# A third pair of PSUM banks for the 1x1 convs of blocks 16 to 24, and for the tail of the last batch

### What is the reference?

```python
# x: (8, 64, 192, 192) f32; per image:
h = afno(group_norm(x)) + x               # 32x32 modes of a 2D FFT, two complex layers
residual = h
feats = gelu(conv1x1(group_norm(h), fe_w, fe_b))
out = sum(gelu(conv1x1(feats, shared_w[s], shared_b[s])) / 2 for s in range(2))
idx, wts = top4(gate(feats.mean(pixels)))         # 4 of 16 experts
for e, g in zip(idx, wts):
    out += gelu(conv1x1(feats, expert_w[e], expert_b[e])) * g
out += residual
```

### What was edited?

A table gives each conv its bank pair: 0, 2 or 4 in rotation in blocks 16 to 24, and from block 16 to the end in the last batch; elsewhere pair 0 or 2 by parity as before. A conv now waits for the gelu that last read its own bank pair. Two waits guard banks 4 and 5: the conv of block 17 waits for the units and the gate's scores of its batch, and the first srows of a batch waits for the last gelu that reads pair 4.

```diff
+FREE_FROM, FREE_TO = 16, 25
+def conv_banks():
+    banks, free, last = [], [], {}
+    for h in range(2 * B * BLOCKS):
+        b, i = divmod(h // 2, BLOCKS)
+        if FREE_FROM <= i < FREE_TO or (b == B - 1 and i >= FREE_FROM):
+            bank = (0, 2, 4)[(h - 2 * (b * BLOCKS + FREE_FROM)) % 3]
+        else:
+            bank = 2 * (h % 2)
+        banks.append(bank)
+        free.append(last.get(bank, -1) + 1)
+        last[bank] = h
+    return banks, free
+BANK_OF, GELUS_BEFORE = conv_banks()
+LAST_THIRD = [max(h for h in range(2 * (b + 1) * BLOCKS) if BANK_OF[h] == 4) for b in range(B)]
...
                 if v == 0:
                     pe.wait_ge(s_gall, (b + 1) * ROUNDS)
+                    if b:
+                        pe.wait_ge(s_gelu, OPEN + LAST_THIRD[b - 1] + 1)
...
-                pe.wait_ge(s_gelu, OPEN + 2 * m + c - 1)
+                h = 2 * m + c
+                if GELUS_BEFORE[h]:
+                    pe.wait_ge(s_gelu, OPEN + GELUS_BEFORE[h])
+                if i == FREE_FROM + 1 and c == 0:
+                    pe.wait_ge(s_h, OPEN + (b + 1) * PAIRS)
+                    pe.wait_ge(s_idx, b + 1)
...
-                        i = mm(ps[to, 2 * c + q, :], w[rows, :], ...)
+                        i = mm(ps[to, BANK_OF[h] + q, :], w[rows, :], ...)
...
-                a(y_buf[m % YBUFS][:, :, c, :], ps[:, 2 * c:2 * c + 2, :], ACT.Gelu, bias=bias)
+                a(y_buf[m % YBUFS][:, :, c, :], ps[:, BANK_OF[2 * m + c]:BANK_OF[2 * m + c] + 2, :], ACT.Gelu, bias=bias)
```

More of the change, by code:

```diff
@@ L623, in conv @@
                         pe.wait_ge(s_wsel[k], (b + 1) * 16)
-                pe.wait_ge(s_gelu, OPEN + 2 * m + c - 1)
+                h = 2 * m + c
[4 more added lines that the diff above has]
+                    pe.wait_ge(s_idx, b + 1)
                 for p, to in enumerate(halves):
                     for q, rows in enumerate(halves):
-                        i = mm(ps[to, 2 * c + q, :], w[rows, :], big_f[rows, v * PAIR + p * BANK:v * PAIR + (p + 1) * BANK], start=True, stop=True)
+                        i = mm(ps[to, BANK_OF[h] + q, :], w[rows, :], big_f[rows, v * PAIR + p * BANK:v * PAIR + (p + 1) * BANK], start=True, stop=True)
                 i.then_inc(s_conv, 1)
@@ L748, in gelu @@
                 act.wait_ge(s_add, OPEN + m - YBUFS + 1)
-                a(y_buf[m % YBUFS][:, :, c, :], ps[:, 2 * c:2 * c + 2, :], ACT.Gelu, bias=bias).then_inc(s_gelu, 1)
+                a(y_buf[m % YBUFS][:, :, c, :], ps[:, BANK_OF[2 * m + c]:BANK_OF[2 * m + c] + 2, :], ACT.Gelu, bias=bias).then_inc(s_gelu, 1)
             for v in range(CHAINED, EARLY):
```

### Where does the old version spend its time?

How to read it: one execution, slowest core, us unless ns; L and a number is a source line. 1 busy time by engine, 2 the same in 40 slices (tenths; PEclk the granted TensorE clock), 3 DMA queues, 4 the chain that set the end, 5 groups by cost and what they waited for, 6 DMA issues and landing times.

```text
span 1626.3 us, 43474 instructions
## 1 busy us (share of the span) xinstructions
PE 1487.1 (91%) x18000; PEld 632.0 (39%) x18000; DVE 1456.5 (90%) x1533; ACT 1294.9 (80%) x1487; POOL 81.9 (5%) x91
## 2 busy tenths in 40 slices
PE   4789999998999999999999999999999999999886
PEld 2344555555533333334334423433343334333211
DVE  3578777776899999999999899989999999999998
ACT  2344554444798999999999989998999999999997
POOL 2000000000010001000000100010001001000100
PEclk9899999999999999999999999999999999999999
DMA  9999999974825671874477257627752782575034
GB/s 202 225 239 238 227 236 238 237 184 124 167 41 148 173 148 32 208 187 75 102 183 189 29 137 202 148 39 184 179 107 65 183 221 34 132 188 151 5 104 129
DMA packets 202956, 245.55 MB, mean 151 GB/s; under 512 B 129800, under 2 KB 131152, under 8 KB 202800
## 3 DMA queue, kind: packets, MB, share of 16 engines
q1 hardware_dynamic: 200064, 236.15, 63.3%
q0 software_dynamic: 2736, 7.15, 1.4%
HBM read 161.46 MB, written 81.79 MB: 150 GB/s over the span
## 4 chain that ended last, share of the span: by engine, by line
PE 51%; ACT 22%; issue 20%; DVE 3%; DMA 2%; SPq 1%; POOL 1%; POOLq 0%; DVEq 0%; ACTq 0%; PEldq 0%
PE ps L627 32%; ACT y_buf L749 19%; PE ps L497 8%; PE ps L509 7%; DMA big_h<-x 1%; SPq L357 1%; PE ps L485 1%; ACT g_all L690 1%; DVE big_h L1010 1%; PE ps L457 1%; ACT big_f L695 1%; DVE g_all L851 0%; PE ps L467 0%; PE ps L536 0%; PE ps L563 0%
## 5 line engine op out<-in xcount | busy, mean ns | idle before, releaser
L749 ACT ACTIVATE y_buf<-ps,w_sel 128x1024 f32<-128x1024 f32 x576 | 621.1, 1113 | 67.5 <-PE ps L627 67.5
L1010 DVE SCALAR_TENSOR_TENSOR big_h<-y_buf,gate,big_h 128x2048 f32<-128x2048 f32 x287 | 664.8, 2348 | 4.5 <-ACT y_buf L749 2.4
L627 PE MATMUL ps<-big_f,w_sel 64*64 64x512 f32 x4608 | 597.6, 606 | 50.7 <-ACT y_buf L749 50.7
L1010 DVE SCALAR_TENSOR_TENSOR big_h<-y_buf,big_h 128x2048 f32<-128x2048 f32 x144 | 326.7, 2287 | 8.5 <-ACT y_buf L749 5.7
L749 ACT ACTIVATE y_buf<-ps,w_cols 128x1024 f32<-128x1024 f32 x288 | 312.6, 1113 | 21.1 <-PE ps L627 20.8
L627 PE MATMUL ps<-big_f,w_sh 64*64 64x512 f32 x2304 | 301.3, 601 | 17.0 <-ACT y_buf L749 16.9
L627 PEld LDWEIGHTS ps<-big_f,w_sel 64*64 64x64 f32 x4608 | 136.0, 132 | 410.0 <-ACT y_buf L749 303.2
L851 DVE CUSTOM_DVE_ANT_0 g_all<-big_h 128x576 f32<-128x576 f32 x256 | 177.8, 754 | 37.6 <-DMA big_h<-x 33.5
L860 DVE SCALAR_TENSOR_TENSOR big_h<-big_h,alpha,ps 128x1024 f32<-128x1024 f32 x144 | 183.6, 1275 | 11.3 <-PE ps L497 11.3
L695 ACT ACTIVATE big_f<-ps,febias 128x1024 f32<-128x1024 f32 x144 | 159.5, 1107 | 13.6 <-PE ps L509 13.6
L457 PE MATMUL ps<-big_h,c_by 64*64 64x384 f32 x1536 | 144.3, 507 | 28.2 <-DMA big_h<-x 27.1
(11 more groups left out here) (142 smaller groups left out, 694.6 us busy)
## 6 DMA issues: line engine op xcount, KB each, us to landing
big_h<-x SPq DMA_DIRECT2D x128, 576.0 KB, 21.5
big_h<-x SPq DMA_DIRECT2D x144, 512.0 KB, 7.5
out<-big_h SPq DMA_DIRECT2D x142, 512.0 KB, 6.0
modes_scratch<-big_f POOLq DMA_DIRECT2D x16, 256.0 KB, 8.3
big_h<-modes_scratch SPq DMA_DIRECT2D x64, 64.0 KB, 3.4
big_h<-modes_scratch SPq DMA_DIRECT2D x112, 32.0 KB, 3.4
modes_scratch<-big_f POOLq DMA_DIRECT2D x16, 128.0 KB, 8.6
w_sel<-p_experts SPq DMA_DIRECT2D x32, 32.5 KB, 1.8
```

Source lines behind the costliest of these rows:

```text
L627: i = mm(ps[to, 2 * c + q, :], w[rows, :], big_f[rows, v * PAIR + p * BANK:v * PAIR + (p + 1) * BANK], start=True, stop=True)
L749: a(y_buf[m % YBUFS][:, :, c, :], ps[:, 2 * c:2 * c + 2, :], ACT.Gelu, bias=bias).then_inc(s_gelu, 1)
L1010: stt(hv, y_buf[m % YBUFS].rearrange("p q j n -> p q (j n)"), 0.5 if i < SBLOCKS else gate[:, k:k + 1], hv, MUL, ADD)\
```

### What were the times without the change?

| what | value |
|---|---|
| measured, three runs | 1628.68, 1637.25, 1637.06 us; median 1637.06 us |
| profiled execution, its own time | 1627.98 us |
| its span | 1626.3 us |
| PE busy | 1487.1 us (91%) |
| DVE busy | 1456.5 us (90%) |
| ACT busy | 1294.9 us (80%) |
| chain that ended last | PE 51%, ACT 22%, issue 20%, DVE 3% |

### What was expected?

DVE was taken as the limit, with the loop of PE and ACT almost matched. Gains of 5 + 1.5 + 3.5 = 10 us from a mean near 1634 us gave a forecast of 1625 us, range 1616 to 1638 us.

### Faster or slower?

The edit saved 1.0% of the run time.

The changed kernel takes 1614.92 us (median of four runs, 1613.97 to 1615.79) against 1634.77 us for the kernel before in the same comparison (1628.68 to 1637.25). The ratio is 0.9896, with a 95% interval of 0.9863 to 0.9929: faster by about 1%. The two profiled executions have spans of 1626.3 and 1614.1 us, 12.2 us apart. About half of the runs of before lie near 1637 us, for a reason in a stage that the change doesn't touch (last experiment); the two traces, which are free of it, are the better measure of what the change does.

The account below looks back on a forecast made before the run.

Parts of the forecast that it names:

- Faster, by about 10 us: Whole kernel: 10 us off a mean near 1634 us; chance 0.49 for faster by over 0.5%.
- DVE as the limit, ACT and PE only just not: Blocks with a third bank pair: DVE's add of 2.352 us almost matches a loop of about 2.33 us a block.
- 5 us from DVE's idle time in the free stretch: Blocks 16 to 24: DVE's own idle time of 0.6 us a stretch is saved, eight times, 5 us.
- 1.5 us in the last batch: Last batch: perhaps 0.05 us a block over 29 blocks, as adds whose input is ready overlap a little.
- 3.5 us, as the lead shortens the gate's waits: Gate: the lead of ACT and PE saves a quarter of 2.1 us of waits, 0.5 us in seven batches.
- The way to a slower kernel: Block 17's waits and gate matmuls: PE out of step, units stalled 1 us a batch, 1643 us; chance of slower 0.05.

Follow-up runs that it names:

- last experiment: The kernel before, unchanged, profiled twice more to see what parts its runs near 1628 us from those near 1637 us: 1629.39 and 1637.03 us.

### Why was the prediction right in its direction and partly wrong in its sum?

**What made the kernel faster.** In the blocks without units, which are the steps that make the next batch's features (blocks 16 to 24 of each batch, here the free stretch), the loop of PE and ACT over two bank pairs was the limit, and not DVE. A conv waited for the gelu two before it, a block took 2.36 us on the mean, and each add started about 0.03 us after its gelu had ended. With three bank pairs ACT runs 14 gelus in 14.14 us, 2.02 us a block, and DVE's adds follow at their own pace of 2.26 us. That pays twice. In the free stretch eight adds take 18.11 us instead of 18.79 us, start to start. And ACT comes out of it with a lead: the gelu of block 25 ends 1.6 us before its add starts, against 0.03 us before. The lead is kept through the units and spent as they end, where ACT was the late one: DVE no longer waits 0.81 us there, and reaches the gate's first step 1.30 us sooner behind its last image. With one wait added that drains ACT's lead to 0.2 us after the free stretch, the first gain stayed (18.10 us), the second was gone, and the kernel took 1622.85 us, against 1614.92 us with the change and 1634.77 us before. Of that loss 1.5 us fell in one batch at a lower clock, by its trace.

**Faster, by about 10 us.** Right in direction. The spans of the two traces differ by 12.2 us. Even so the forecast of 1625 us was 10 us too high, and the measured median lies just below its range of 1616 to 1638 us. The base of the forecast was a mean of three runs, two of them near 1637 us, and the slowest of the changed kernel's four runs took 1615.79 us. In the trace of another run near 1637 us 7.6 us are lost ahead of the first gate, in the Fourier stage, at a granted clock of 0.95 to 0.97. So the medians are 19.9 us apart and the traces 12.2. Of 18 runs of three kernels with the third pair in the free stretch (the changed one, one without it in the tail, one with the lead drained) none lies over 4 us above the fastest of its kernel; of 23 runs of the kernel before 12 do. That is hardly luck of the runs, but why the change should shift it, no run shows.

**DVE as the limit, ACT and PE only just not.** This step missed. It set an add's record of 2.352 us against a loop of 2.33 us, which was the length of a chosen stretch divided by nine. The loop took 2.36 us, and adds whose input is ready start 2.26 us apart, as their records overlap. In the units, too, the loop is the slower of the two: in both traces DVE takes 5.72 us for two blocks with a unit, and ACT 5.77 us for the same. DVE is the limit there only as long as ACT's lead lasts; in the batch shown it shrank from 1.1 to 0.5 us before the change, and from 2.4 to 1.9 us with it.

**5 us from DVE's idle time in the free stretch.** The size was near (0.68 us in each of seven batches, 4.8 us), the mechanism was off. DVE's idle time there went only from 0.5 to 0.3 us. What shrank is the time from one add to the next, as above, and the profile shows most of that as busy.

**1.5 us in the last batch.** Right: 35 adds took 81.20 us, the loop's 2.32 us a block, and take 79.66 us. But the third pair isn't needed to the end for it. With it in blocks 16 to 24 alone the 35 adds took 79.66 us too, and the kernel 1615.76 us.

**3.5 us, as the lead shortens the gate's waits.** This step failed. The gate's waits for ACT and PE are 16.8 us before and 17.8 us after. The lead is spent just ahead of the gate, in blocks 6 to 10 of the batch: DVE's idle time before shared adds fell from 8.5 to 1.6 us. And it was sized too small: of the 10.97 us from the first to the last gate the free stretch makes 4.8 us, so the lead brings 6.2 us, 0.9 us a batch and not 0.5. In the three quickest of the first six batches it is 1.1 us: gate to gate 149.0 us in the changed kernel, against 150.1 us with the lead drained. In the others DVE's new waits for loads of x (1.6 us in all) and its longer ones for PE in the gate (1.9 us in all) take part of it back.

**The way to a slower kernel.** A slower kernel was possible if PE, running ahead, reached block 17's new waits and the gate's small matmuls out of step and stalled the units, 1 us a batch. It did not come; of it the trace shows only those 1.9 us in the gate. The two waits that guard banks 4 and 5 cost nothing that the trace shows: PE reaches block 17 after the gate's choice, and the first image of the units follows DVE's eight adds without a gap. The Trainium skill, "PSUM — Partial Sum Buffer", section "PSUM bank collisions raise a hardware error", asks that PSUM be guarded with semaphores by bank and quadrant, or by bank in the simple form. These waits go by bank; no run here shows what happens without them.

### What carries over to other kernels?

When two engines are matched within a few per cent, busy shares don't tell which one is the limit. Compare start-to-start distances, and look at whether an instruction starts right behind what it waits for: records that overlap by 0.09 us when the input is ready can hide a wait of that size. A wait on an engine that is "not the limit" in one stage still has a price if the two change roles: count what a lead made in one stage buys in the next stage where the other engine is late. And give a scarce buffer only where the lead is built; here 9 of 54 blocks were enough, even in the last batch.

### What did the runs show of the hardware that I had not expected?

DVE's adds of 128x2048 last 2.35 us in either kernel, but when their input is ready they start 2.26 us apart: the records overlap by 0.09 us. When each waits for its gelu they start as far apart as the gelus end, 2.32 and 2.41 us by turns, and the profile shows only 0.05 to 0.06 us idle before every second one. The Trainium skill, "VectorE: DVE Perf Modes", section "The DRAIN you can't avoid", says that the next operation does not start until the pipe is empty, but that one which is not held starts earlier; the trace agrees with the second half, by the overlap of 0.09 us.

Two pauses of PE of 1.91 and 1.32 us, close together, went with a granted clock of 0.81 and 0.84 in the stretch of 10 us that holds them and in the next one, and the convs behind took 5.40 us for three instead of 3.18 us. A single pause of 1.91 us went with a lower clock (0.83) in one batch of seven. Of the two levels, 1.2 and 2.4 GHz, the slower one was granted for part of these stretches. The Trainium skill, "TensorE: Matmul & The Clock Gate", section "Part 1: The HAM clock gate", says that activity is what releases the throttle; the trace agrees as far as the clock fell once PE had paused. An experiment that inserts waits on PE thus measures the clock as well.
